# A decoder layer on eight cores: new order and banks in the heads, all FP4 decoding moved out of the feed-forward

**Trace summary.** The page is one execution under the profiler, slowest core; times in us unless marked ns, Lnnn a source line. Parts: engine busy times, 40 slices in busy tenths (PEclk is TensorE's granted clock), DMA queues, the critical chain, the costliest instruction groups (busy, mean ns, idle before and its releaser), DMA issues.

```text
span 398.3 us, 5954 instructions; the slowest of 8 cores (392.2 to 398.3 us)
## 1 busy us (share of the span) xinstructions
PE 357.1 (90%) x2114; PEld 307.1 (77%) x2114; DVE 326.1 (82%) x657; ACT 198.1 (50%) x329; POOL 85.0 (21%) x55
## 2 busy tenths in 40 slices
PE   6479889999999999999897989898888888888896
PEld 3268778788888888888786779797777777777785
DVE  0977979677877769799855889999999999999972
ACT  1436545544554654477524625555555555555430
POOL 0223842444444422666311000000000000000000
PEclk9959999999999999999988999999999999999999
DMA  7980543533371124240240004555465645562001
GB/s 170 275 224 5 115 158 98 105 107 106 86 219 31 63 81 158 81 142 30 100 159 22 0 2 111 204 151 158 159 155 154 158 155 159 158 158 81 26 2 53
DMA packets 15757, 45.60 MB, mean 114 GB/s; under 512 B 1648, under 2 KB 2416, under 8 KB 15728
## 3 DMA queue, kind: packets, MB, share of 16 engines
q1 hardware_dynamic: 15728, 45.23, 40.0%
HBM read 44.70 MB, written 0.52 MB: 114 GB/s over the span
## 4 chain that ended last, share of the span: by engine, by line
PE 46%; DVE 32%; issue 16%; ACT 2%; DMA 2%; SPq 1%; DVEq 0%; ACTq 0%
PE bank L382 11%; PE bank L383 11%; PE bank L384 11%; DVE w_lo L954 6%; DVE w_f L947 5%; PE bank L487 3%; DVE g_lo L1072 2%; DVE gated L1065 2%; DMA x_others<-x_in 2%; PE bank L441 2%; DVE value L933 2%; DVE value L932 2%; PE bank L462 1%; PE bank L465 1%; PE bank L463 1%
## 5 line engine op out<-in xcount | busy, mean ns | idle before, releaser
L382 PE MATMUL bank<-xT,w_hi 128*128 128x256 f32 x252 | 70.6, 280 | 0.0
L384 PE MATMUL bank<-xT,w_lo 128*128 128x256 f32 x252 | 70.4, 279 | 0.0
L383 PE MATMUL bank<-xT,w_hi 128*128 128x256 f32 x252 | 70.3, 279 | 0.0
L643 ACT ACTIVATE w_hi<-w_f 128x1024 fp32r<-128x1024 f32 x48 | 50.5, 1055 | 32.4 <-DVE w_f L947 31.5
L947 DVE SCALAR_TENSOR_TENSOR w_f<-value,scales 128x1024 f32<-128x1024 fp8e4 x48 | 57.4, 1223 | 2.8 <-DVE w_lo L954 0.5
L346 POOL TENSOR_TENSOR wh_lo<-wqk_raw,wh_hi 128x1024 fp32r<-128x1024 f32 x16 | 39.3, 2455 | 75.6 <-ACT wh_hi L643 75.6
L954 DVE TENSOR_TENSOR w_lo<-w_f,w_hi 128x1024 fp32r<-128x1024 f32 x45 | 53.6, 1217 | 0.3 <-ACT w_hi L643 0.3
L382 PEld LDWEIGHTS bank<-xT,w_hi 128*128 128x128 f32 x252 | 47.3, 188 | 0.6
L383 PEld LDWEIGHTS bank<-xT,w_hi 128*128 128x128 f32 x252 | 47.2, 187 | 0.6
L384 PEld LDWEIGHTS bank<-xT,w_lo 128*128 128x128 f32 x252 | 47.4, 188 | 0.0
L382 PE MATMUL bank<-xT,wh_hi 128*128 128x256 f32 (+1 forms) x128 | 43.4, 339 | 0.2 <-DVE xT L857 0.2
(11 more groups left out here) (120 smaller groups left out, 824.6 us busy)
## 6 DMA issues: line engine op xcount, KB each, us to landing
codes<-codes_in SPq DMA_DIRECT2D x16, 768.0 KB, 6.8
wqk_raw<-wqk_in SPq DMA_DIRECT2D x16, 512.0 KB, 3.9
scales<-scales_in SPq DMA_DIRECT2D x16, 512.0 KB
wv_raw<-wv_in SPq DMA_DIRECT2D x16, 256.0 KB, 6.1
wo_raw<-wo_in SPq DMA_DIRECT2D x16, 256.0 KB, 4.2
scales<-scales_in SPq DMA_DIRECT2D x16, 256.0 KB
cx<-ctx_in SPq DMA_DIRECT2D x2, 256.0 KB, 3.7
x<-x_in SPq DMA_DIRECT2D x2, 256.0 KB, 6.7
```

The lines of the kernel that those rows point to most:

```text
L382: pe.matmul(dst, hi, rhi, start=first, stop=False)
L383: pe.matmul(dst, hi, rlo, start=False, stop=False)
L384: return pe.matmul(dst, lo, rhi, start=False, stop=last)
L643: act.activation(dst, src, ACT.Copy).then_inc(done, 1)
```

**Timings so far.**

- time, median of 3 runs: 400.19 us (399.55 to 400.93)
- the profiled execution's own time: 400.18 us
- its span, slowest core (cores 392.2 to 398.3): 398.3 us
- TensorE busy, share of the span: 357.1 us, 90%
- VectorE busy: 326.1 us, 82%
- ScalarE busy: 198.1 us, 50%
- GpSimd busy: 85.0 us, 21%
- moved by DMA: 45.60 MB
- mean granted clock of TensorE, slowest core: 0.978

**Computes.**

```python
x = x + attention(layernorm(x))                    # 16 heads of 128, causal, RoPE, fp32
x = x + cross_attention(layernorm(x), ctx_1024)    # one head of 128 over ctx, no mask
x = x + ffn(layernorm(x))

# x: (4, 512, 512) fp32, ctx_1024: (4, 512, 256)
# ffn: Wg, Wu: (4096, 512), Wd: (512, 4096), FP4 codes, two in a word, one scale for 32 of them
low, high = W_packed & 15, W_packed >> 4 & 15
W = LUT[interleave(low, high)] * repeat(scales, 32)
gate, up = xt @ Wg.T, xt @ Wu.T
out = (gelu_tanh(gate) * up) @ Wd.T
```

**Modification.**

- Codes are loaded as bytes, so ScalarE packs nothing; all 16 chunks are decoded in heads 0 to 13 (two each in heads 11 and 12), as VectorE's last work in a head, into a buffer that holds every chunk. The feed-forward decodes nothing. `separate` and `combine` write directly into that buffer. The gate and up weights have their scales laid out in another way, and the down scales are loaded once.
- The context moves from the queries' bank to the upper half of the bank that holds the first tile's scores, and two transposed probability tiles move to the other scores bank. So `scores(u)` waits for the low part of the context of head u - 1 (`s_clo`), and `contexts` and `project` no longer wait for the next head's queries or for `s_clo`.
- `c_hi` and `c_lo` have two buffers. TensorE transposes the probabilities before the tile of values, and the context comes ahead of one or both output tiles.
- VectorE makes the low part of the probabilities before those of queries and keys; ScalarE copies the probabilities first.
- The first chunk's weights are scaled and split in heads 13, 14 and 15 instead of 10, 11 and 12; some tiles lie at other addresses.

```diff
-WORDS_PER_SCALE = BLK // 2
-SCALE_ROWS = P // WORDS_PER_SCALE
+BLOCKS = D // BLK
+ROWS_PER_BLOCK = P // BLOCKS
+SCRATCH = 1024
+RING = 4
+LAST_DECODED = 12
...
+DECODED = {s: (s,) for s in range(11)}
+DECODED.update({11: (11, 12), 12: (13, 14), 13: (15,)})
...
-        codes = place("codes", [P, 3 * D], I32)
-        packed = place("packed", [P, 2, 3 * D], U8)
-        bits = place("bits", [P, 3, 3 * D // 4], I32)
-        value = place("value", [P, 2, 2, 3 * D], FP8)
-        scales = [place("scales0", [P, 3 * D], F32), None]
+        value_at = cursor[0]
+        value = place("value", [P, NF, 3, 2, D], FP8)
+        value_end = cursor[0]
+        packed = place("packed", [P, RING, 3 * D], U8)
+        bits = place("bits", [P, 3, D // 4], I32)
+        scales_gu, scales_dn = place("scales_gu", [P, 2, 2 * FW], F32), place("scales_dn", [P, D], F32)
...
-        CTX = bank[Q_BANK][:, Q:2 * Q]
-        LAST_CTX = (CTX[:, 0:P], bank[K_BANK][:, 0:P])
+        CTX = bank[SA_BANK][:, Q:2 * Q]
+        LAST_CTX = (bank[Q_BANK][:, 0:P], bank[K_BANK][:, 0:P])
...
-        FIRST_WEIGHTS = (10, 11, 12)
+        FIRST_WEIGHTS = (13, 14, 15)
...
             def ffn_codes(d):
-                needs(sp, s_pack, d)
-                sp.dma_start(codes[:, :], codes_in[d]).then_inc(s_codes, 16)
-            def ffn_scales(d, part):
-                if d == 1:
-                    sp.wait_ge(s_wqk_lo, H)
+                needs(sp, s_dec, d - RING + 1)
+                sp.dma_start(packed[:, d % RING, :], codes_in[0, d]).then_inc(s_codes[d % RING], 16)
+            def ffn_scales(d):
                 if d >= 2:
-                    sp.wait_ge(s_wf, nth_unit(d - 2, part + 1))
-                cols = (slice(0, 2 * D), slice(2 * D, 3 * D))[part]
-                src = scales_in[d, :, cols].unsqueeze(1).broadcast_to([SCALE_ROWS, WORDS_PER_SCALE, cols.stop - cols.start])
-                sp.dma_start(scales[d % 2][:, cols], src).then_inc(s_scales[part][d % 2], 16)
+                    sp.wait_ge(s_wf, nth_unit(d - 2, 1))
+                src = scales_gu_in[d].unsqueeze(1).broadcast_to([BLOCKS, ROWS_PER_BLOCK, 2 * FW])
+                sp.dma_start(scales_gu[:, d % 2, :], src).then_inc(s_scales_gu[d % 2], 16)
...
             head_weights(3)
+            ffn_codes(0)
             head_weights(4)
+            ffn_codes(1)
+            ffn_codes(2)
             for u in range(5, PIECES):
                 head_weights(u)
                 if u - 5 < KC:
                     value_weights(3, u - 5)
-                elif u == 9:
-                    ffn_codes(0)
-                    ffn_scales(0, 0)
-                    ffn_scales(0, 1)
-                if u in (13, 14, 16):
-                    ffn_codes((13, 14, 16).index(u) + 1)
-            for d in range(1, NF):
-                ffn_scales(d, 0)
-                if 3 < d + 1 < NF:
-                    ffn_codes(d + 1)
-                ffn_scales(d, 1)
+                for d in DECODED.get(u - 2, ()):
+                    ffn_codes(d)
+                if u == 14:
+                    ffn_scales(0)
+                    ffn_scales(1)
+                    sp.dma_start(scales_dn[:, :], scales_dn_in).then_inc(s_scales_dn, 16)
+            for d in range(2, NF):
+                ffn_scales(d)
...
-                if qk == 0:
-                    needs(pe, s_clo, u - 1)
...
+                needs(pe, s_clo, u)
...
-                turn(SA_BANK, 2 * P, PB + P)
-                turn(SA_BANK, 3 * P, PB + 3 * P).then_inc(s_pt, 1)
+                turn(SB_BANK, 0, PB + P)
+                turn(SB_BANK, P, PB + 3 * P).then_inc(s_pt, 1)
...
-                pe.matmul(dst, c_hi[:, rows], w_hi_u, start=u == 0, stop=False)
-                pe.matmul(dst, c_hi[:, rows], w_lo_u, start=False, stop=False)
+                pe.matmul(dst, c_hi[:, u % 2, rows], w_hi_u, start=u == 0, stop=False)
+                pe.matmul(dst, c_hi[:, u % 2, rows], w_lo_u, start=False, stop=False)
                 pe.wait_ge(s_clo, splits)
-                pe.matmul(dst, c_lo[:, rows], w_hi_u, start=False, stop=u == H - 1).then_inc(s_out, 1)
-            def output(u):
-                for t in range(QT):
-                    output_tile(u, t, u + 1)
+                pe.matmul(dst, c_lo[:, u % 2, rows], w_hi_u, start=False, stop=u == H - 1).then_inc(s_out, 1)
...
             def contexts(u):
                 g = u // G
                 cols = slice(u % G * HD, (u % G + 1) * HD)
                 pe.wait_ge(s_vc, TT * (g + 1))
-                needs(pe, s_clo, u)
-                pe.wait_ge(s_qk_lo[0], min(u + 2, H))
                 pe.wait_ge(s_ptc, 2 * u + 2)
...
                 scores(s)
                 project(s + 1, 1)
                 project(s + 1, 0)
+                transpose_probs(s)
                 if s in VALUES:
                     values(*VALUES[s])
-                transpose_probs(s)
+                elif s > 0:
+                    output_tile(s - 1, 0, s)
+                contexts(s)
                 if s > 0:
-                    output(s - 1)
-                contexts(s)
+                    if s in VALUES:
+                        output_tile(s - 1, 0, s)
+                    output_tile(s - 1, 1, s)
...
             last_head, group, head_cols = H - 1, (H - 1) // G % 2, slice((H - 1) % G * HD, ((H - 1) % G + 1) * HD)
             scores(last_head)
-            output(last_head - 1)
+            for t in range(QT):
+                output_tile(last_head - 1, t, last_head)
...
                 copy((pT_hi if u // G < SPLIT_GROUPS else pT)[:, 0:SPLIT_LEN], bank[PT_BANK][:, :], s_ptc)
                 act.wait_ge(s_pt, 2 * u + 2)
-                copy(pT[:, 4 * P:6 * P], bank[SA_BANK][:, 2 * P:4 * P], s_ptc)
+                copy(pT[:, 4 * P:6 * P], bank[SB_BANK][:, 0:2 * P], s_ptc)
             def hi_of_context(u):
                 act.wait_ge(s_pv, u + 1)
-                copy(c_hi[:, :], CTX, s_chi)
-            def pack_codes(d):
-                act.wait_ge(s_codes, 16 * (d + 1))
-                needs(act, s_dec, d - 1)
-                low = codes[:, :].bitcast(U8).rearrange("p (n four) -> p n four", four=4)[:, :, 0]
-                copy(packed[:, d % 2, :], low, s_pack)
+                needs(act, s_out, QT * (u - 1))
+                copy(c_hi[:, u % 2, :], CTX, s_chi)
             def hi_of_ffn(chunk, w):
                 act.wait_ge(s_wf, nth_unit(chunk, w))
+                if chunk == 1:
+                    act.wait_ge(s_wqk_lo, H)
+                    act.wait_ge(s_pv, H + 1)
                 needs(act, (s_gate, s_up, s_down)[w], (1, 1, QT)[w] * (chunk - 1))
                 copy(w_hi[chunk % 2][:, w, :, :], w_f[:, w, :, :], s_fw_hi)
...
                 if s + 2 < H:
                     hi_of_query_key_weights(s + 2)
                 hi_of_output_weights(s + 2)
-                if s in (8, 11, 12):
-                    pack_codes((8, 11, 12).index(s))
                 if s in FIRST_WEIGHTS:
                     hi_of_ffn(0, FIRST_WEIGHTS.index(s))
+                if s > 0 and (s - 1) // G + 2 < NG:
+                    hi_of_value_weights((s - 1) // G + 2, (s - 1) % G)
+                copy_probs(s)
+                hi_of_qk(s + 1, 1)
+                hi_of_qk(s + 1, 0)
                 if s in VALUES:
-                    hi_of_qk(s + 1, 1)
-                    hi_of_qk(s + 1, 0)
                     copy_values(*VALUES[s])
-                    copy_probs(s)
-                else:
-                    copy_probs(s)
-                    hi_of_qk(s + 1, 1)
-                    hi_of_qk(s + 1, 0)
-                if s // G + 2 < NG:
-                    hi_of_value_weights(s // G + 2, s % G)
...
-                if f + 4 < NF:
-                    pack_codes(f + 4)
...
             def lo_of_context(u):
                 dve.wait_ge(s_chi, u + 1)
-                dve.tensor_tensor(c_lo[:, :], CTX, c_hi[:, :].bitcast(F32), ALU.subtract).then_inc(s_clo, 1)
+                needs(dve, s_out, QT * (u - 1))
+                dve.tensor_tensor(c_lo[:, u % 2, :], CTX, c_hi[:, u % 2, :].bitcast(F32), ALU.subtract).then_inc(s_clo, 1)
+            def coded(d):
+                word = packed[:, d % RING, :].bitcast(I32).rearrange("p (w c) -> p w c", w=3)
+                return word, *(value[:, d, :, nib, :].bitcast(I32) for nib in range(2))
             def separate(d):
-                word = packed[:, d % 2, :].bitcast(I32)
-                dve.wait_ge(s_pack, d + 1)
+                word, low, high = coded(d)
+                dve.wait_ge(s_codes[d % RING], 16 * (d // RING + 1))
                 needs(dve, s_dec, d)
-                dve.tensor_scalar(bits[:, 0, :], word, NIBBLE_SIGN, 4, ALU.bitwise_and, ALU.logical_shift_left)
-                dve.tensor_scalar(bits[:, 1, :], word, NIBBLE_MAG, 2, ALU.bitwise_and, ALU.logical_shift_left)
-                dve.tensor_scalar(bits[:, 2, :], word, HIGH_MAG, 2, ALU.bitwise_and, ALU.logical_shift_right).then_inc(s_bits, 1)
```

(136 more changed lines are left out.)

**Outcome.** The kernel now needs 2.8% more time.

The changed kernel takes 411.27 us (median of four runs, 409.82 to 411.91) against 399.87 us before: ratio 1.0276, 95% interval 1.0247 to 1.0305. It is slower, where 394 us were forecast. The profiled execution took 411.91 us, with a span of 410.1 us on the slowest core and a mean granted clock of 0.962 there.

What follows compares the result with a forecast made beforehand. VectorE was taken to bound the feed-forward, while TensorE was busy throughout the heads. From 400 us, 18 came off the feed-forward and 12 were added in the heads: about 394 us, range 384 to 404.

Steps and rivals of the forecast that it cites:

- The feed-forward: VectorE bounds a chunk; without decoding it falls to about 8.0 us, TensorE bounds at 8.4 to 8.7: 18 us off.
- The heads: Decoding fits VectorE's idle time, but the next head's scores wait behind it for the context's low part: 12 us more.
- Heads 3 to 10: Scores 0.7 us late in each head, 0.6 more with a split tile of values: 7.4 us for these eight.
- Heads 0 to 2: Scores 0.7 us late in each head, 0.6 more with a split tile of values: a loss of 2.7 us.
- Heads 11 and 12: The second decodings in these two heads add about 4.5 us.
- Heads 13 and 14: The wait of 2.3 us ahead of two late contexts goes; 2 us counted back.
- The other side: Loop from context over VectorE to scores costs 2 us per head, clock falls more often: about 406 us; slower 0.17.

**Why the prediction was wrong.**

The prediction was 394 us, range 384 to 404: 18 us off the feed-forward, 12 us more in the heads. The kernel took 411.27 us.

**The main cause.** The change made the kernel 11.4 us slower (411.27 against 399.87 us) because a decoding of 2.24 us stands in VectorE's queue ahead of the low part of the context, and the next head's scores, which now share a bank with the context, wait for that low part: TensorE waited for it 13 times, 29.0 us in all. The longest of these waits, 7.5 us in head 0, is mostly one for late codes, for which the decoding itself waited. With nothing changed but the order of these two pieces of work on VectorE, the kernel took 386.2 us: 25 us less, and faster than before the change by 14 us. The rule of the Trainium skill that fits is on the page "PSUM — Partial Sum Buffer", section "Engine vs sequencer instructions": the queue of VectorE is strictly first in, first out. The trace agrees: in head 7 the high part was ready at 149.79, VectorE started its last two decoding steps at 150.80 and 151.28, and the low part only at 151.75. By the same page, section "PSUM bank collisions raise a hardware error", the wait on the scores can't simply be left out either: it wants semaphores by bank and quadrant of partitions rather than by address. No run here tried it without.

**The feed-forward: the mechanism right, the win a little larger.** The step said that VectorE bounds a chunk, that one decoding less brings it to about 8.0 us, that TensorE then bounds the chunk at 8.4 to 8.7 us, and that 18 us come off. A chunk fell from 10.10 us (the prediction had 10.00, the length of the window that it read) to 8.24, with TensorE busy throughout and VectorE's busy time down from 9.93 to 8.11. That is 1.86 us in each of 13 steps between gated products, 24.2 us, and not 1.4. The last two steps grew from 12.4 to 16.1 us together, which the prediction didn't have and no run here looked into, so 20.5 us came off in all. The decoding's move alone did it: with the decoding back in the feed-forward, and the rest of the change kept, a chunk took 10.48 us.

**The heads: the wait was named, its size was wrong.** The prediction named the wait of the scores for the low part behind the decoding, and counted 12 us for all heads. They took 32.8 us more. This is the step that failed, in four terms and in one that it left out, the clock:

- Heads 3 to 10 were to lose 0.7 us each and 0.6 more with a split tile of values: 7.4 us for these eight. Measured: 9.7. The decoding was priced at 1.87 us from the kernel before and takes 2.24 us now, which in eight heads is 3.0 us and covers the difference: two of its steps, which now write into the large buffer, take 0.54 us and not 0.35. With the decoding put back into the feed-forward a chunk took 10.48 instead of 10.10 us, which fits the same term. The page "VectorE: DVE Perf Modes" of the Trainium skill, section "What auto-detection actually checks", lets one-source work on SBUF run at double rate only if the outermost dimensions of source and destination are both even or equal. The new destination has three separate pieces. The slower steps agree with that rule if the contiguous source counts as one run of 384, and not if it counts as three pieces, which would equal the destination's. The step that still writes to one contiguous piece takes 0.35 us as before. No run changed the layout alone, so this reason is not shown.
- Heads 0 to 2 were to lose 2.7 us. Measured: 13.8. The codes of chunk 0 came 5.66 us too late in head 0, which the prediction had not looked for: their load stands in the queue behind four loads of value weights, which waited for their buffer until 39.12, and behind the head weights that follow them; it was issued at 44.25 and landed 10.5 us later. In head 1 the scaling of the cross-attention's input (1.67 us) also stands ahead of the low part, and TensorE waited 3.2 us. With the low part first, these heads lost 3.0 us only; with the codes earlier instead, head 0 fell from 19.7 to 14.0 us on a core at the higher clock.
- Heads 11 and 12, with two decodings each, were to lose about 4.5 us. Measured: 8.2, on top of 23.0. TensorE waited up to 3.5 us before the scores.
- Heads 13 and 14 were to win 2 us. They lost 1.1. With the low part first they won 2.8 us.
- The sum had no term for TensorE's clock, which fell in and after the long waits. TensorE was busy for 13.0, 13.0 and 13.5 us in heads 1, 2 and 12, at mean granted clocks of 0.90, 0.88 and 0.90, and for 11.5 us in heads 3 and 11 at 1.00. That makes the lower clock worth about 5 us of the loss, an estimate from these rows of one core.

**The other side, as it was named, came about in part.** The prediction's strongest way to slower was a loop that costs 2 us a head and a clock that falls more often, 24 us more in the heads and 406 us. The heads lost 32.8 us, and the mean granted clock went from 0.978 to 0.962, so the clock's part was seen. But the loop cost 1.2 us a head in heads 3 to 10, and not 2; the rest came in heads 0 to 2, 11 and 12, for reasons that this side didn't name. That it lies nearer to the measured time is partly luck.

**What the new order costs by itself.** With the decoding put back alone the heads took 176.5 us together, against 175.3 before. So order and banks are nearly free: neither they nor the decoding cost much by themselves, but a decoding that stands ahead of the low part in one queue does.

**What to carry to other kernels.**

When work is moved into an engine's idle time, look at which piece of work ends that idle time, and put the filler behind it: the idle time before the context's low part was a wait for another engine, and the filler ahead of it delayed everything that hangs on it, while the same filler one place later cost nothing in heads 3 to 10, with a single decoding each (91.6 us together, and 91.7 before the change). Move a wait and a filler in one change only after asking what now stands between them. Price moved work with the layout that it will have, and check that the data of its first round is loaded by then. Look also for what else stands ahead in the same queue in single rounds, as the scaling of 1.67 us in head 1 did.

**What the runs showed of the hardware.**

- A VectorE operation with one input, on 128x384 int32, took 0.35 us from one contiguous piece to another and 0.54 us when only its destination was split into three pieces a row (the two operations with two inputs took 548 ns each before and 558 and 552 after, nearly the same in both layouts). No run changed the layout alone.
- TensorE's granted clock (levels of 1.2 and 2.4 GHz) fell during or after single long waits of TensorE: from the end of the wait of 7.46 us on, the next head had a mean of 0.85, and after 3.5 us at the end of head 11 the next had 0.90. Behind the wait of 3.2 us at the end of head 1 it fell on the core shown, while cores 0 and 4 took 12.5 us for the next head, against 14.0 here. The waits of 1.0 to 1.6 us in heads 3 to 10 left it at 1.00 on the core shown. The page "TensorE: Matmul & The Clock Gate" of the Trainium skill, section "HAM oscillation — how this bites in real kernels", tells of the same pattern behind waits for DMA.
- With the codes loaded earlier and the waits left in, two cores of one execution were granted means of 0.80 and 0.81 from 40 to 170 us (0.91 over the whole span), where two others had 0.97 in that stretch. Their spans were 5 to 8 us longer than those of the other six. What set this off is open.
